# A feed-forward layer's rounding on VectorE: floor from the unrounded row, distance formed on the large constant

## The chip, the cores and the metric

One core of a Trainium2 chip runs the whole model. TensorE (PE) multiplies, VectorE (DVE), ScalarE (ACT) and GpSimd (POOL) work on rows, SyncE issues DMAs. The metric is the device time of one execution in microseconds, the median of several runs.

## The reference, cut to what matters

Four layers follow one another, each an attention block and a feed-forward block that are added to x. The change lies in the feed-forward block of the third layer, which quantises to multiples of 1/256 and replaces gelu by straight lines between 33 points, 0.25 apart:

```python
def float2fix(x, mantissa_bits):
    s = jnp.float32(2.0 ** mantissa_bits)
    q = jnp.round(x * s) / s
    return x + jax.lax.stop_gradient(q - x)

def pwlin_gelu_basic(x, mantissa_bits_in, mantissa_bits_out):
    xq = float2fix(x, mantissa_bits_in)
    y = jnp.interp(xq, _PWL_X, _PWL_Y)          # _PWL_X = linspace(-4, 4, 33)
    y = jnp.where(xq > 4.0, xq, jnp.where(xq < -4.0, jnp.float32(0.0), y))
    return float2fix(y, mantissa_bits_out)

h = jnp.einsum('bsd,df->bsf', x, w1) + b1       # 128 -> 512
h = float2fix(h, MANT_BITS)                     # MANT_BITS = 8
h = pwlin_gelu_basic(h, MANT_BITS, MANT_BITS)
h = float2fix(h, MANT_BITS)
out = jnp.einsum('bsf,fd->bsd', h, w2) + b2
return float2fix(out, MANT_BITS)
```

x has 2 batches of 512 positions by 128 channels. `_PWL_Y` is the exact gelu at the 33 points.

## The kernel before

Everything stays on the chip from one layer to the next. x lies as 128 channels (partitions) by 512 positions for each of two batches b. Each engine has a program written out by hand, and semaphores (`wait_ge`, `then_inc`) are the only tie between the engines. Nothing is scheduled by a tool: an engine takes its instructions in the order in which its block issues them, and a wait holds up all that stands behind it on that engine.

The feed-forward block in question (`ffn2` in the code of each engine) has four hidden parts j of 128 rows for each batch, so eight rows of work, numbered m = 4 b + j, each a tile of 128x512 f32. For one m the steps are:

- TensorE, `ffn2_up` (L1225): w1 times the normalised x into PSUM.
- ScalarE, `ffn2_scaled` (L1638): 256 (h + b1) into the tile `hq(b, j)`.
- VectorE, `quantise(m)` (L2404 to L2417), below.
- ScalarE, `gelus(m)` (L1651, L1652): the exact gelu at both ends of the interval, from `floored(j)`, into `y01(j, 0)` and `y01(j, 1)`.
- VectorE, `interpolate(m)` (L2424 to L2426): the difference of both ends, times the distance `qt(j)`, times -1/64, plus the lower end, into `hq(b, j)`.
- ScalarE, `rounded(m)` (L1645, L1646): times 256, rounded to a whole number.
- TensorE, `ffn2_down` (L1232): w2 times that, four parts summed in PSUM bank 6.
- VectorE, `finish(b)` (L2431, L2434, L2435): bias, rounding, and the sum with x, which the next layer norm reads.

`MAGIC` is 1.5 x 2^23: adding it to a small f32 rounds the sum to a whole number. `MAGIC64` is 64 x `MAGIC`: adding it rounds to a multiple of 64, which is one interval of 0.25 in units of 1/256. `link` (L1785 on) makes VectorE wait for its own instruction before the next, since the next reads its result.

Around these steps stands other work. `quantise(0)` to `quantise(3)` are issued in the attention before (`attention(1)`), between the closing steps of its second batch: `normalise(1, 1)` (L2151), `add_branch` (L1816 reads the projection that TensorE L973 wrote, L1811 adds it to x). `quantise(4)` to `(6)` stand behind `interpolate(3)`, and `quantise(7)` behind `interpolate(4)`. The layer norm of a batch is: centring by TensorE (L601), square on ScalarE (L1337), mean by TensorE (L611), logarithm and exponential on ScalarE (L1345, L1347, with a table load L1331 where gelu tables were in place), and the product on VectorE (`norm_scale`, L1800). One such norm (5, batch 1) feeds `ffn2_up(1)`, and the next (6, batch 0), which waits for `finish(0)`, opens the next attention through `project_q` (L857) and `kv_tables` (L2034). `keep_warm` (L625) are matmuls whose result nobody reads.

On ScalarE the order is: gelus 0 to 2, the square and exponential of norm (5, 1), gelus 3, `ffn2_scaled(1)` for j = 0, 1, rounded 0, `ffn2_scaled(1)` for j = 2, 3, rounded 1, gelus 4, rounded 2 and 3, gelus 5, keys and values of the next attention, rounded 4, gelus 6 and 7, the square and exponential of norm (6, 0), rounded 5 and 6, the queries, rounded 7.

Of the kernel before, what the change touches and what calls it, by code (L numbers as in the profile page):

```python
# [19 lines left out]
MAGIC = 12582912.0  # L20
MAGIC64 = 64 * MAGIC
# [37 lines left out]
def bass_flamingo_gated_layers_kernel(nc, xT, g8, const, l0, att, f0, f1, f2, f3, f3big, rows, am_tok, am_T,  # L59
                  ik_tok, ik_T, mif, mbf_tok, mbf_T, outT):  # L60
    f32, bf16, i32 = mybir.dt.float32, mybir.dt.bfloat16, mybir.dt.int32
    ALU, ACT, AX = mybir.AluOpType, mybir.ActivationFunctionType, mybir.AxisListType
    V, A, P, E = nc.vector, nc.scalar, nc.gpsimd, nc.tensor

    with ExitStack() as ctx:
# [386 lines left out]
        def hq(b, j):  # L452
            if b == 0:
                return arena[:, n_f3 + 4096 + j * T:n_f3 + 4096 + (j + 1) * T]
            return (h_lo[:, 0:2, :].rearrange("p r t -> p (r t)").bitcast(f32),
                    h_lo[:, 2:4, :].rearrange("p r t -> p (r t)").bitcast(f32), hid[:, 1, :], spare)[j]
# [34 lines left out]
        def between(j):  # L491
            return gbc[:, 4 + j % 2, :]

        def qt(j):
            return hi_f32[:, j, :]
# [4 lines left out]
        def y01(j, i):  # L500
            return gbc[:, 2 * j + i, :] if j < 2 else hid2[:, 2 * (j - 2) + i, :]

        def floored(j):
            return gbc[:, 6 + j, :] if j < 2 else hi_f32[:, 2 + j, :]
# [1279 lines left out]
        def _(dve):  # L1784
            def link(ins):  # L1785
                steps["dve"] += 1
                ins.then_inc(dve_step, 1)
                dve.wait_ge(dve_step, steps["dve"])
# [364 lines left out]
            def attention(a):  # L2153
# [52 lines left out]
                if a == 1:  # L2206
                    kv_tables(2, 0)
                    quantise(0)
                    quantise(1)
# [4 lines left out]
                if a == 1:  # L2214
                    quantise(2)
# [188 lines left out]
            def quantise(m):  # L2404


                b, j = m // 4, m % 4
                dve.wait_ge(*h256.after(b, j))
                if m:
                    dve.wait_ge(*q2_ready.after((m - 1) // 4, (m - 1) % 4))  # L2410
                n = hq(b, j)
                link(V.tensor_scalar(n, n, MAGIC, -MAGIC, ALU.add, ALU.add))
                if m >= 4:
                    dve.wait_ge(*gelu2.after(0, m - 4))
                link(V.tensor_scalar(floored(j), n, -31.5, MAGIC64, ALU.add, ALU.add))
                V.scalar_tensor_tensor(qt(j), floored(j), MAGIC64, n, ALU.subtract, ALU.subtract
                                       ).then_inc(q2_ready.sem, 1)  # L2417

            def interpolate(m):
                b, j = m // 4, m % 4  # L2420
                d = between(j)
                dve.wait_ge(*gelu2.after(b, j))
                dve.wait_ge(*q2_ready.after(b, j))
                link(V.tensor_tensor(d, y01(j, 1), y01(j, 0), ALU.subtract))  # L2424
                link(V.tensor_tensor(d, d, qt(j), ALU.mult))
                V.scalar_tensor_tensor(hq(b, j), d, -1.0 / 64, y01(j, 0), ALU.mult, ALU.add).then_inc(sum_ready.sem, 1)  # L2426

            def finish(b, parts=(0, 1)):
# [8 lines left out]
            def ffn2():  # L2437
                for m in range(8):
                    interpolate(m)
                    if m == 1:  # L2440
                        norm_scale(5, 1)
                    if m == 2:
                        overwritten_keys(4)
                    if m == 3:
                        for n in (4, 5, 6):
                            quantise(n)
                    if m == 4:
                        quantise(7)
                        finish(0)
                    if m == 5:  # L2450
                        kv_rest(2, 1)
                    if m == 6:
                        norm_scale(6, 0)
                        kv_tables(2, 1)
                dve.wait_ge(*qf_ready.after(2, 0))
                rest(q_lo, qf, qst_ready.sem)
                finish(1, (0,))
# [138 lines left out]
```

## Time and profile before

| | us |
|---|---|
| median of 3 runs | 596.84 |
| lowest and highest | 596.13, 597.25 |
| the profiled execution, whole | 595.34 |
| its span in the trace | 593.3 |
| VectorE busy in the span | 407.6 (777 instructions) |
| ScalarE busy in the span | 294.2 (503 instructions) |
| TensorE matmuls busy in the span | 538.7 (3022 instructions) |

The span is what the trace covers; the 2.04 us more of the whole lie around it. Busy time of an engine is an average over all stages. The stage of the change runs from about 377 us, where the first `quantise` starts, to about 424 us, where the next attention's first scores are prepared. TensorE's granted clock is 0.995 of full over the whole run.

### The profile page before, as it was taken

The page shows a single profiled execution, that of the slowest core. Times are in us where ns is not written, and L with a number is a line of the kernel's source. Part 1 is how long each engine was busy: PE and PEld are TensorE (multiplying, and loading weights), DVE is VectorE, ACT ScalarE, POOL GpSimd, SP SyncE. Part 2 cuts the span into 40 slices and gives each one's busy share as a digit, 9 for nine tenths or more (in the row PEclk, how much of TensorE's full clock was granted, in tenths as well). Part 3 has the DMA queues.
Part 4 walks back from the last instruction along what each step waited for, and adds up shares of the span by engine and source line. Part 5 has one row for each costly group of instructions (what it writes and reads, how often), then busy time and mean ns, then how long its engine had stood idle before and what let it go on. Part 6 is the DMA issues. An engine that isn't in the chain of part 4 may idle for free.

```text
span 593.3 us, 8101 instructions
## 1 busy us (share of the span) xinstructions
PE 538.7 (91%) x3022; PEld 220.8 (37%) x3048; DVE 407.6 (69%) x777; ACT 294.2 (50%) x503; POOL 37.5 (6%) x55
## 2 busy tenths in 40 slices
PE   8989999888999999999898888978789899999996
PEld 3334444333344443334333333333333233344342
DVE  2987999869562546677777643399676657578667
ACT  3633513264725256444344754598453545654652
POOL 4000000024200000220221000000000000000000
PEclk9999999999999999998999999999999999999999
DMA  6598670085010000000000000000000000000000
GB/s 195 144 224 191 182 214 3 0 311 248 1 32 1 2 0 1 1 1 0 2 1 1 0 1 1 0 1 2 0 1 0 1 2 1 0 1 19 1 1 18
DMA packets 6200, 26.73 MB, mean 45 GB/s; under 512 B 1354, under 2 KB 2922, under 8 KB 4178
## 3 DMA queue, kind: packets, MB, share of 16 engines
q1 hardware_dynamic: 6162, 26.22, 15.3%
q8 instruction: 24, 0.39, 0.3%
q14 instruction: 14, 0.11, 0.1%
HBM read 25.53 MB, written 0.69 MB: 44 GB/s over the span
## 4 chain that ended last, share of the span: by engine, by line
PE 66%; DVE 20%; issue 6%; ACT 5%; DMA 1%; POOL 1%; DVEq 0%; POOLq 0%; ACTq 0%
PE ps L582 4%; PE ps L580 4%; PE ps L690 4%; PE ps L581 4%; PE ps L586 4%; PE ps L955 4%; PE ps L958 3%; PE ps L589 3%; PE ps L587 3%; PE ps L945 3%; DVE early L2108 3%; PE ps L946 3%; PE ps L601 3%; PE ps L611 2%; PE ps L887 2%
## 5 line engine op out<-in xcount | busy, mean ns | idle before, releaser
L1792 DVE TENSOR_TENSOR work<-work 128x512 bf16<-128x512 f32 x96 | 66.4, 697 | 34.9 <-ACT work L1685 25.8
L1685 ACT ACTIVATE work<-ps,f_sb 128x512 f32<-128x512 f32 x64 | 43.5, 687 | 42.7 <-PE ps L582 42.7
L2108 DVE TENSOR_REDUCE early<-ps 128x4 f32<-128x308 f32 x96 | 40.6, 475 | 25.1 <-PE ps L895 17.3
L580 PE MATMUL ps<-xn,arena 128*128 128x512 bf16 x124 | 48.8, 394 | 1.5 <-DVE work L2373 1.2
L582 PE MATMUL ps<-xn,arena 128*128 128x512 bf16 x127 | 49.7, 391 | 0.1
L581 PE MATMUL ps<-xn_lo,arena 128*128 128x512 bf16 x127 | 48.6, 383 | 0.5 <-issue 0.3
L1508 ACT ACTIVATE work<-ps 77x512 f32<-77x512 f32 x64 | 34.4, 587 | 23.0 <-PE ps L946 23.0
L690 PE MATMUL ps<-work,early 78*32 78x512 bf16 x640 | 41.6, 380 | 2.3 <-DVE work L1889 1.9
L625 PE MATMUL ps<-ones_bf 128*128 128x512 bf16 x158 | 39.9, 391 | 1.0 <-POOL ones_bf L1725 1.0
L945 PE MATMUL ps<-work,early 128*77 128x512 bf16 x96 | 37.0, 385 | 3.5 <-ACT work L1492 3.4
L1624 ACT ACTIVATE work<-ps 128x512 f32<-128x512 f32 x32 | 19.0, 597 | 41.8 <-PE ps L582 41.8
L586 PE MATMUL ps<-work,arena 128*128 128x512 bf16 x93 | 36.4, 391 | 2.4 <-DVE work L2317 1.5
L946 PE MATMUL ps<-work,early 128*77 128x512 bf16 x96 | 36.4, 379 | 0.0
L587 PE MATMUL ps<-work,arena 128*128 128x512 bf16 x92 | 35.6, 387 | 0.5 <-issue 0.5
L1743 POOL TENSOR_TENSOR work<-work 128x512 bf16<-128x512 f32 x24 | 25.0, 1040 | 163.2 <-DVE work L2373 137.7
L2373 DVE TENSOR_TENSOR work<-work,ps 128x512 f32<-128x512 f32 x32 | 22.0, 686 | 19.3 <-ACT work L1624 13.8
L589 PE MATMUL ps<-work,arena 128*128 128x512 bf16 x92 | 34.7, 377 | 0.4 <-DVE work L1792 0.2
L1430 ACT ACTIVATE arena<-ps 128x512 f32<-128x512 f32 x20 | 12.0, 598 | 44.5 <-PE ps L690 44.5
L887 PE MATMUL ps<-early,work 128*128 128x308 bf16 x96 | 26.3, 297 | 7.1 <-DVE early L2108 3.9
L1508 ACT ACTIVATE work<-ps,padT 77x512 f32<-77x512 f32 x32 | 20.9, 681 | 16.3 <-PE ps L948 16.3
L1889 DVE TENSOR_SCALAR work<-work,const_sb 78x4096 bf16<-78x4096 bf16 x20 | 25.4, 1274 | 2.9 <-DMA work<-i_rows 2.8
L955 PE MATMUL ps<-work,early 77*32 77x512 f32 x192 | 25.4, 601 | 0.0
(342 smaller groups left out, 991.9 us busy)
## 6 DMA issues: line engine op xcount, KB each, us to landing
work<-i_rows SPq DMA_DIRECT2D x20, 640.0 KB, 6.0
arena<-f3big SPq DMA_DIRECT2D x1, 4096.0 KB, 21.9
arena<-f SPq DMA_DIRECT2D x1, 3076.0 KB, 11.8
f_sb<-f SPq DMA_DIRECT2D x1, 1160.0 KB, 6.5
arena<-att SPq DMA_DIRECT2D x1, 772.5 KB, 7.3
early<-f SPq DMA_DIRECT2D x1, 514.5 KB, 12.6
x<-xT SPq DMA_DIRECT2D x2, 256.0 KB, 3.4
outT<-x SPq DMA_DIRECT2D x2, 256.0 KB, 2.0
```

The costliest lines, as they stand in the source:

```text
L580: E.matmul(out, w, high(r), start=start, stop=False)
L581: E.matmul(out, w, r_rest, start=False, stop=False)
L582: return E.matmul(out, high(w_rest), high(r), start=False, stop=stop)
L586: E.matmul(out, high(w_rest), high(r), start=start, stop=False)
L587: E.matmul(out, w, high(r), start=False, stop=False)
L589: return E.matmul(out, w, r_rest, start=False, stop=stop)
L690: last = E.matmul(out[32 * j:32 * j + 32, :], tab[:, b, v, part, g, q, :], oh[:, n % 2, q * T:(q + 1) * T], start=(part, i) == (0, 0), sto ...
L945: E.matmul(out, kt[:, b, n, :], qs[b][:, n // HG, :], start=True, stop=False)
L946: last = E.matmul(out, sel_shift[:, n, :], shift_hi, start=False, stop=a != 0)
L1508: A.activation(pT[:, n % RING, :], PSQ[(b * H + n) % 3][0:M, :], ACT.Exp, **(dict(bias=padT[:, b:b + 1]) if a == 0 else {})).then_inc(pT_r ...
L1792: ins = V.tensor_tensor(out, src, high(src), ALU.subtract)
L2108: V.tensor_reduce(nmx[:, b, t, HG * g:HG * g + HG], score_bank(b, u)[:, 0:HG * M].rearrange("p (h m) -> p h m", h=HG), AX.X, ALU.max, nega ...
```

## The change

`quantise(m)` had three VectorE instructions. The first rounded `hq` to a whole number in place (L2412), the second took that minus 31.5 and rounded it to a multiple of 64 on top of `MAGIC64` (L2415), and the third formed the exact multiple minus the whole number (L2416). Now there are two. The first takes the unrounded `hq` minus 32 and rounds that to a multiple of 64. The second adds `MAGIC - MAGIC64` and subtracts the unrounded `hq`; its first sum is a multiple of 64 on top of `MAGIC`, so its second rounds the distance to a whole number, and leaves `MAGIC` in it. `interpolate(m)` takes `MAGIC` off again: its middle instruction, a product of two tiles, becomes one that subtracts a constant from one tile and multiplies by the other. The wait for `gelu2` of four parts before, which stood between the first and the second instruction, stands ahead of the first one now.

```diff
             def quantise(m):
                 b, j = m // 4, m % 4
                 dve.wait_ge(*h256.after(b, j))
                 if m:
                     dve.wait_ge(*q2_ready.after((m - 1) // 4, (m - 1) % 4))
-                n = hq(b, j)
-                link(V.tensor_scalar(n, n, MAGIC, -MAGIC, ALU.add, ALU.add))
                 if m >= 4:
                     dve.wait_ge(*gelu2.after(0, m - 4))
-                link(V.tensor_scalar(floored(j), n, -31.5, MAGIC64, ALU.add, ALU.add))
-                V.scalar_tensor_tensor(qt(j), floored(j), MAGIC64, n, ALU.subtract, ALU.subtract
+                link(V.tensor_scalar(floored(j), hq(b, j), -32.0, MAGIC64, ALU.add, ALU.add))
+                V.scalar_tensor_tensor(qt(j), floored(j), MAGIC - MAGIC64, hq(b, j), ALU.add, ALU.subtract
                                        ).then_inc(q2_ready.sem, 1)

             def interpolate(m):
...
                 link(V.tensor_tensor(d, y01(j, 1), y01(j, 0), ALU.subtract))
-                link(V.tensor_tensor(d, d, qt(j), ALU.mult))
+                link(V.scalar_tensor_tensor(d, qt(j), MAGIC, d, ALU.subtract, ALU.mult))
                 V.scalar_tensor_tensor(hq(b, j), d, -1.0 / 64, y01(j, 0), ALU.mult, ALU.add).then_inc(sum_ready.sem, 1)
```

On VectorE, at the end of the attention before, `normalise` (L2151) is followed by `quantise(2)`, the two instructions of `add_branch` and `quantise(3)`. Lines of the kernel after are one or two lower than those of before.

```order
 L2151 TENSOR_TENSOR work<-ps,work 128x512
-L2412 TENSOR_SCALAR arena<-arena 128x512
-L2415 TENSOR_SCALAR arena<-arena 128x512
-L2416 SCALAR_TENSOR_TENSOR arena<-arena 128x512
+L2414 TENSOR_SCALAR arena<-arena 128x512
+L2415 SCALAR_TENSOR_TENSOR arena<-arena 128x512
 L1816 TENSOR_SCALAR y_tmp<-ps,arena 128x512
 L1811 SCALAR_TENSOR_TENSOR x<-y_tmp,tg,x 128x512
```

One instruction fewer stands ahead of L1816, which TensorE's projection releases.

On VectorE, in the second half of the block, `quantise(7)` and `finish(0)` (now L2430, L2433, L2434) stand behind `interpolate(4)`:

```order
+L2423 TENSOR_TENSOR work<-work 128x512
+L2424 SCALAR_TENSOR_TENSOR work<-arena,work 128x512
+L2425 SCALAR_TENSOR_TENSOR work<-work 128x512
+L2414 TENSOR_SCALAR arena<-work 128x512
+L2415 SCALAR_TENSOR_TENSOR arena<-arena,work 128x512
+L2430 TENSOR_SCALAR y_tmp<-ps,b2x 128x512
+L2433 TENSOR_SCALAR y_tmp<-y_tmp,b2x 128x512
+L2434 TENSOR_TENSOR x<-y_tmp,x 128x512
```

Nothing changed its place: VectorE has 569 such rows where it had 577, and the rows of the other engines are the same.

## Rows read from the trace of the kernel before

**Rows 1.** Windows view, 386 to 396 us: us, busy PE, PEld, DVE, ACT, POOL, clock.
```profile
386.00:396.00 10.00, 6.83 (x22) 2.46 (x22) 9.62 (x17) 9.90 (x13) 0.00 (x0) 1.00 0.00 1
```

**Rows 2.** Single-line views: line, engine, count, duration ns min/median/max, starts, shapes.
```profile
L2412 DVE TENSOR_SCALAR arena<-arena x4: 416/422/427, 377.5 to 389.6; 128x512 f32<-128x512 f32 x4
...
L2416 DVE SCALAR_TENSOR_TENSOR arena<-work,arena x2: 693/693/693, 378.4 to 380.2; 128x512 f32<-128x512 f32 x2
...
L2425 DVE TENSOR_TENSOR work<-work,arena x8: 691/691/694, 391.9 to 418.7; 128x512 f32<-128x512 f32 x8
...
L1811 DVE SCALAR_TENSOR_TENSOR x<-y_tmp,tg,x x8: 751/752/969, 97.4 to 492.2; 128x512 f32<-128x512 f32 x8
```

**Rows 3.** VectorE timeline: start us, us, line, output<-inputs, idle before and releaser.
```profile
386.07 0.69 DVE L2151 TENSOR_TENSOR work<-ps,work 128x512 f32<-128x512 f32 x1 [5.21 <-ACT work L1521]
386.68 0.42 DVE L2412 TENSOR_SCALAR arena<-arena 128x512 f32<-128x512 f32 x1
387.13 0.43 DVE L2415 TENSOR_SCALAR arena<-arena 128x512 f32<-128x512 f32 x1
...
388.20 0.75 DVE L1816 TENSOR_SCALAR y_tmp<-ps,arena 128x512 f32<-128x512 f32 x1
...
395.28 0.68 DVE L1800 TENSOR_TENSOR xn<-ps,rstd 128x512 f32<-128x512 f32 x1
...
405.29 0.69 DVE L2424 TENSOR_TENSOR work<-work 128x512 f32<-128x512 f32 x1
...
408.87 0.74 DVE L2431 TENSOR_SCALAR y_tmp<-ps,b2x 128x512 f32<-128x512 f32 x1
...
416.04 0.69 DVE L1800 TENSOR_TENSOR xn<-ps,rstd 128x512 f32<-128x512 f32 x1 [0.73 <-ACT rstd L1347]
```

**Rows 4.** ScalarE timeline, 391 to 421 us.
```profile
391.56 1.28 ACT L1331 ACT_TABLE_LOAD   x1
392.86 0.69 ACT L1345 ACTIVATE rstd<-ps,eps_col 128x512 f32<-128x512 f32 x1
393.58 0.63 ACT L1347 ACTIVATE rstd<-rstd 128x512 f32<-128x512 f32 x1
...
396.15 0.71 ACT L1652 ACTIVATE work<-arena,refl 128x512 f32<-128x512 f32 x1
397.18 0.69 ACT L1638 ACTIVATE work<-ps,b1x 128x512 f32<-128x512 f32 x1 [0.33 <-PE ps L1225]
398.04 0.69 ACT L1638 ACTIVATE work<-ps,b1x 128x512 f32<-128x512 f32 x1 [0.17 <-PE ps L1225]
...
405.20 0.63 ACT L1646 ACTIVATE arena<-arena 128x512 f32<-128x512 f32 x1
...
410.51 0.71 ACT L1652 ACTIVATE work<-arena,refl 128x512 f32<-128x512 f32 x1
412.08 0.60 ACT L1337 ACTIVATE sq<-ps 128x512 f32<-128x512 f32 x1 [0.86 <-PE ps L601]
412.70 1.28 ACT L1331 ACT_TABLE_LOAD   x1
414.66 0.69 ACT L1345 ACTIVATE rstd<-ps,eps_col 128x512 f32<-128x512 f32 x1 [0.68 <-PE ps L611]
...
420.16 0.63 ACT L1645 ACTIVATE work<-work 128x512 f32<-128x512 f32 x1 [1.21 <-DVE work L2426]
```

**Rows 5.** TensorE matmul timeline, 386 to 414 us.
```profile
386.81 1.12 PE L973 MATMUL ps<-work,arena 128*128 128x512 f32 x2 [1.20 <-DVE work L2151]
...
396.02 3.70 PE L1225 MATMUL ps<-xn,early 128*128 128x512 f32 x8 [1.78 <-DVE xn L1800]
...
404.83 2.18 PE L1232 MATMUL ps<-arena,early 128*128 128x512 f32 x4
...
410.92 1.12 PE L601 MATMUL ps<-x,center_w 128*128 128x512 f32 x2 [1.97 <-DVE x L2435]
...
413.60 1.02 PE L611 MATMUL ps<-sq,mean_w 128*128 128x512 f32 x2
```

## The prediction

> **What bounds the kernel now.** I read the chain that ended last first, then the windows, then the timelines of the three engines around the block. Only 377 to 424 us of the 593.3 us span contain an instruction that the change touches, so the question is which wait ends last there. From 386 us both VectorE and ScalarE are nearly full: in 386 to 396 us they are busy for 9.62 and 9.90 of 10 us, at a granted TensorE clock of 1.00, while TensorE has 6.83 us [rows 1]. So the reader should look for two engines in turn, not for one. VectorE runs without a gap from 386.07 us until it waits for ScalarE's L1347 at 416.04 us [rows 3]. ScalarE has five waits in that stretch: two short ones for TensorE's L1225 at 397.18 and 398.04 us, one for L601 at 412.08, one for L611 at 414.66, and last one for VectorE's L2426 at 420.16 [rows 4]. TensorE's own waits all lead back to VectorE: L1225 at 396.02 us waits for the product L1800, L601 at 410.92 us for the sum L2435 [rows 5]. VectorE's instructions therefore set when these waits end, as long as ScalarE's own queue isn't later.
>
> **What is removed and added.** Eight instructions L2412 go, each 422 ns [rows 2]. What one costs on VectorE is the distance from its start to that of the next, 387.13 - 386.68 = 0.45 us [rows 3]; in the later parts it is 0.46 us by the same view. Two of the eight, for m = 0 and 1, start at 377.5 us and 379.25 us and are followed by 5.21 us of idle time that ends with ScalarE's L1521 [rows 3]: they are worth nothing. Six are left, 2.74 us. The floor instruction and the distance keep their form, so I take nothing for them. The middle instruction of `interpolate` changes from a product at 691 ns to a scalar_tensor_tensor with the same two f32 tiles. The nearest row is L2416, which has two f32 SBUF tiles and a constant: 693 ns; the furthest is L1811 with a column as its scalar: 752 ns [rows 2]. I take +2 ns, with +61 ns for the range; below zero nothing speaks for a gain, as it is one more operation on the same operands. The wait for `gelu2` that moves ahead of the floor instruction was met long before (the gelus of batch 0 are over before m = 4 is quantised), and only the floor and the distance stand behind it.
>
> The Trainium skill, "Vector Engine (DVE) Microarchitecture Reference", section "7. Points that are easy to get wrong", speaks against this edit: a scalar_tensor_tensor with two SBUF sources that aren't bf16 runs at half throughput. Were that meant against a plain product, the eight new instructions would be the dear part of the change. L2416 is just such an instruction, and its 693 ns against 691 ns of L2425 don't bear it out [rows 2]; it becomes a rival.
>
> **First half, up to the product of norm (5, 1).** Behind L2151 the saving for m = 2 is 0.45 us, but L1816 reads what TensorE's L973 writes, which ends at 386.81 + 1.12 = 387.93 us [rows 3, 5]. With 0.04 us to pass it on, L1816 can start at 387.97 instead of 388.20: 0.23 us of the 0.45. m = 3 gives its whole 0.45. So L1800 moves from 395.28 to 394.60 us. Its other releaser is ready by then: ScalarE's L1347 ends at 393.58 + 0.63 = 394.21 us [rows 4]. ScalarE's square and logarithm before it are set by its own queue (table loads and six gelus) and stay. L1225 starts 0.68 us earlier, at 395.34 us.
>
> **ScalarE picks this up.** L1652 at 396.15 us lets a next instruction start some 0.61 us later, at 396.76. The first L1638, now at 397.18, then starts at 396.77, and the second, released by TensorE, 0.68 us before 398.04 [rows 4]. Both of its waits are gone, and its queue runs 0.68 us ahead from there. Nothing else in that queue becomes late: the gelus of m = 4 need `quantise(4)`, which itself is 0.68 us or more earlier.
>
> **Second half, up to finish(0).** VectorE gains 3 x 0.46 us more on m = 4 to 6, so L2424 moves from 405.29 to 403.23 us, where its gelus end at about 402.8, and 0.45 us on m = 7. L2431 could thus start 2.51 us earlier, at 406.36 [rows 3]. It reads the last of four parts of L1232. That part follows ScalarE's L1646, which ends at 405.20 + 0.63 us [rows 4], and TensorE's group ends at 404.83 + 2.18 = 407.01 us [rows 5]. With ScalarE 0.68 us ahead this is 406.33, and with 0.04 us it is 406.37. So L2431 gains 2.50 us, by a hair. L601 on TensorE follows: 410.92 - 2.50 = 408.42 us; the nine warming matmuls ahead of it end at about 408.1.
>
> **Norm (6, 0): ScalarE is late next.** L601 would let the square start at 412.08 - 2.50 = 409.58 us. But ScalarE's last gelu stands at 410.51 us now and 409.83 after, and the square can start 0.61 us behind it, at 410.44 [rows 4]. So the square gains 1.64 us, and 0.86 us of VectorE's saving ends here as slack. The table load follows at 411.06 us. After a load the logarithm can start 392.86 - 391.56 = 1.30 us later [rows 4]: 412.36. The mean L611 starts 0.63 us after the square, is over at 411.07 + 1.12 = 412.19, and TensorE's own queue, 2.68 us from L601 to L611 [rows 5], gives 411.10 for its start: no bound. So L1345 moves from 414.66 to 412.36 us: **2.30 us**. In other words, the gain is ScalarE's waits: 0.68, then 412.08 - 411.12 = 0.96, then 0.66.
>
> The Trainium skill, "ScalarE: Activation LUTs", section "What ACT_TABLE_LOAD costs", gives a load of about 1283 ns and a drain of about 1380 ns behind it, 2.66 us for a switch. The load is 1.28 us in the rows too, but the logarithm stands 1.30 us behind its start, with no drain that holds it [rows 4]. By the page L1345 could not start before 413.72 us, and the gain would be 0.94 us.
>
> **From there on.** L1800 moves from 416.04 to 413.74 us, as VectorE would be free 2.51 us earlier than now, about 412.8 [rows 3]. Then follow `kv_tables`, `interpolate(7)`, ScalarE's L1645 at 420.16 us, which waits for VectorE [rows 4], TensorE's last part and the next attention: one chain, each link released by the one before, with no DMA in it. All shift by 2.30 us, less 2 ns here and there. The **sum**: 595.34 - 2.30 = 593.04 us for the profiled execution (span 591.0). That execution is 1.50 us under the median of the runs shown, so against 596.84 the forecast is 594.54, say 594.5 us, 0.39% less. By the bounds: with 61 ns on three new instructions that lie on this path (m = 0, 1 and 7) the gain is 2.12; were ScalarE no bound at all it would be 2.5 to 2.7.
>
> **Rivals.**
> *The norm on ScalarE keeps its length.* If the logarithm stays 414.66 - 412.70 = 1.96 us behind the start of the load, for another reason than L611 [rows 4], or if VectorE's L1800 at 395.28 us doesn't move since something else releases it, the gain is about 1.6 us: 595.2. For it: the profile names a releaser by inference. Against it: the 1.30 us at the other load. The page's drain belongs here, with 595.9.
> *The gain is used up later.* About 175 us follow. If a wait in the next attention or in the last feed-forward block ends on something that doesn't shift, the time stays within 0.7 us of now: 596.2 to 596.9. Against it: the weights were loaded long before, and every wait that I see behind 420 us is for a shifted engine.
> *Slower: the new scalar_tensor_tensor is dear.* Let one take e longer than the product. VectorE has 416.04 - 412.80 = 3.24 us in hand at the second L1800, seven of them stand before it and one behind, so the gain is 3.24 - 8 e once e is over 0.19 us, and none at e = 0.41 us. At double the product's time, e = 0.69 us, the kernel is 2.3 us slower: 599.1. Against it: the 693 ns of L2416, and 752 ns at the worst of its kind's medians [rows 2].
> That the change doesn't take out what it says is as good as excluded: VectorE's program has eight rows fewer, the others' are the same.
>
> **Chances.** The forecast 0.80, the norm that keeps its length 0.08, the gain used up 0.08, the dear instruction 0.04. A measurement of this kernel can tell about 0.2%, or 1.19 us, from no change (the three runs lie within 1.12 us). Faster by more than that, under 595.65: 0.82, the forecast and most of the first rival. Within it: 0.14. Slower: 0.04. The range takes the forecast's bounds (gain 2.1 to 2.7, so 594.1 to 594.7), a scatter of medians of about 0.5 us either way, and the first rival: 593.6 to 595.7.
>
> **What would show it.** Right: L1816 0.2 us after where L2416 lets it, behind L973; L1638 without a wait; ScalarE without a gap from the first gelus to the logarithm of norm (6, 0), so that its waits for L601 and L611 are gone; VectorE with a wait of about 1 us for L1347 before the second L1800, in place of 0.73; the new instruction at 693 ns; a span near 591.0. Wrong: L1345 or the second L1800 less than 2 us earlier against L2151; the new instruction over 0.75 us; any gap that grows behind 425 us; a granted clock under 1.00 in 386 to 424 us.

## The result, and the profile after

The changed kernel takes 594.52 us (median of 20 runs, 592.73 to 598.55) against 597.41 us of the kernel before (20 runs, 596.07 to 603.09). The ratio is 0.9945, with a 95% interval of 0.9925 to 0.9965. Timed once more on another occasion it was 594.34 us against 597.92 us, ratio 0.9936, interval 0.9911 to 0.9962. The ratios compare executions in the fast state alone (the second timing leaves out one of 12 and two of 27) and aren't the quotients of these medians (0.9952 for the first pair). The span in the trace is 590.7 us, where it was 593.3. The granted clock is 1.00 in 386 to 424 us, before and after.

One execution differs from the next by more than the change is worth, since the part of the program up to 386 us isn't equally long in each, so distances are measured from a fixed point ahead of the new code: the start of VectorE's L2151, at 386.07 us before and 385.74 us after. The 0.33 us between these two come from earlier. 0.24 us of them are there by 112 us, long before the first `quantise`. So of the 2.6 us between the spans 0.33 us are not the change's, and 2.3 us are.

VectorE's timeline after, start, duration, line, shapes, idle time before and its releaser, answers to [rows 3]:

```profile
385.74 0.69 DVE L2151 TENSOR_TENSOR work<-ps,work 128x512 f32<-128x512 f32 x1 [6.13 <-ACT work L1521]
386.35 0.42 DVE L2414 TENSOR_SCALAR arena<-arena 128x512 f32<-128x512 f32 x1
386.80 0.69 DVE L2415 SCALAR_TENSOR_TENSOR arena<-arena 128x512 f32<-128x512 f32 x1
387.65 0.75 DVE L1816 TENSOR_SCALAR y_tmp<-ps,arena 128x512 f32<-128x512 f32 x1 [0.15 <-PE ps L973]
...
394.28 0.68 DVE L1800 TENSOR_TENSOR xn<-ps,rstd 128x512 f32<-128x512 f32 x1
...
402.88 0.68 DVE L2423 TENSOR_TENSOR work<-work 128x512 f32<-128x512 f32 x1
...
406.05 0.75 DVE L2430 TENSOR_SCALAR y_tmp<-ps,b2x 128x512 f32<-128x512 f32 x1
...
413.40 0.69 DVE L1800 TENSOR_TENSOR xn<-ps,rstd 128x512 f32<-128x512 f32 x1 [0.89 <-ACT rstd L1347]
```

L2412 is gone, and the distance (now L2415) starts 0.45 us behind the floor (L2414). L1816 stands 387.65 - 385.74 = 1.91 us behind L2151, before it was 2.13: 0.22 us of the 0.45 us are gained, and the row names TensorE's L973 as what it waits for. The product L1800 is at 8.54 us, before 9.21. The next tile of `interpolate`, L2423, is at 17.14 us (19.22 before), and `finish(0)` at 20.31 us (22.80 before), 2.49 us earlier. The second L1800 waits 0.89 us for ScalarE, where it waited 0.73.

ScalarE's timeline after, answers to [rows 4]:

```profile
391.24 1.28 ACT L1331 ACT_TABLE_LOAD   x1
392.53 0.69 ACT L1345 ACTIVATE rstd<-ps,eps_col 128x512 f32<-128x512 f32 x1
...
395.82 0.71 ACT L1652 ACTIVATE work<-arena,refl 128x512 f32<-128x512 f32 x1
396.43 1.29 ACT L1638 ACTIVATE work<-ps,b1x 128x512 f32<-128x512 f32 x2
...
409.51 0.71 ACT L1652 ACTIVATE work<-arena,refl 128x512 f32<-128x512 f32 x1
410.13 0.58 ACT L1337 ACTIVATE sq<-ps 128x512 f32<-128x512 f32 x1
410.72 1.28 ACT L1331 ACT_TABLE_LOAD   x1
412.02 0.69 ACT L1345 ACTIVATE rstd<-ps,eps_col 128x512 f32<-128x512 f32 x1
412.74 0.63 ACT L1347 ACTIVATE rstd<-rstd 128x512 f32<-128x512 f32 x1
...
417.52 0.63 ACT L1645 ACTIVATE work<-work 128x512 f32<-128x512 f32 x1 [1.22 <-DVE work L2425]
```

Both L1638 stand in one row without a wait. The square L1337 follows the last gelu after 0.62 us, the table load follows the square, and the logarithm L1345 stands 1.30 us behind the load. No wait for TensorE is left between 386 and 417 us. Only the wait for VectorE's last `interpolate` stays, 1.22 us long as before.

TensorE's timeline after, answers to [rows 5]:

```profile
395.02 3.70 PE L1225 MATMUL ps<-xn,early 128*128 128x512 f32 x8 [1.11 <-DVE xn L1800]
...
403.83 2.18 PE L1232 MATMUL ps<-arena,early 128*128 128x512 f32 x4
...
408.10 1.13 PE L601 MATMUL ps<-x,center_w 128*128 128x512 f32 x2
...
410.79 1.09 PE L611 MATMUL ps<-sq,mean_w 128*128 128x512 f32 x2
```

L1225 starts 9.28 us behind L2151 (9.95 before), L601 at 22.36 us (24.85 before).

The three lines of the change, from the views of single lines:

```profile
L2414 DVE TENSOR_SCALAR arena<-arena x2: 419/420/422, 386.3 to 389.1; 128x512 f32<-128x512 f32 x2
...
L2415 DVE SCALAR_TENSOR_TENSOR arena<-arena x2: 693/694/694, 386.8 to 389.6; 128x512 f32<-128x512 f32 x2
...
L2424 DVE SCALAR_TENSOR_TENSOR work<-arena,work x8: 691/692/693, 390.9 to 416.1; 128x512 f32<-128x512 f32 x8
```

The scalar_tensor_tensor that took the product's place has a median of 692 ns, the product had 691 [rows 2].

### The profile page after: what moved, and what is told of

It is laid out like the page before. It is cut to its first block, busy times and chain, and to the rows that moved or that the text cites. A ratio compares the mean times of both kernels' runs of the same rounds, so it can differ in the third digit from the quotient of the medians.

```text
span 590.7 us, 8115 instructions
## 1 busy us (share of the span) xinstructions
PE 540.1 (91%) x3048; PEld 220.2 (37%) x3048; DVE 404.3 (68%) x769; ACT 293.8 (50%) x503; POOL 37.5 (6%) x55
## 4 chain that ended last, share of the span: by engine, by line
PE 67%; DVE 17%; ACT 9%; issue 5%; DMA 1%; POOL 1%; DVEq 0%; POOLq 0%; ACTq 0%
PE ps L580 5%; PE ps L582 4%; PE ps L586 4%; PE ps L581 4%; PE ps L690 4%; PE ps L955 4%; PE ps L958 4%; PE ps L587 3%; PE ps L589 3%; PE ps L945 3%; DVE early L2108 3%; PE ps L946 3%; PE ps L601 2%; PE ps L887 2%; PE ps L611 2%
## 5 line engine op out<-in xcount | busy, mean ns | idle before, releaser
L586 PE MATMUL ps<-work,arena 128*128 128x512 bf16 x96 | 37.6, 392 | 2.4 <-DVE work L2317 1.5
L587 PE MATMUL ps<-work,arena 128*128 128x512 bf16 x96 | 37.2, 387 | 0.0
L589 PE MATMUL ps<-work,arena 128*128 128x512 bf16 x96 | 36.2, 377 | 0.2 <-DVE work L1792 0.2
```

The costliest lines, as they stand in the source:

```text
L586: E.matmul(out, high(w_rest), high(r), start=start, stop=False)
L587: E.matmul(out, w, high(r), start=False, stop=False)
L589: return E.matmul(out, w, r_rest, start=False, stop=stop)
```

## The experiments

All distances in the table are in us from the start of L2151. "Logarithm" is L1345 of norm (6, 0), "rounded(7)" the start of ScalarE's last L1645. Each row of the table is one profiled execution; what the kernels are is said below, in turn. The whole times of most are those of single executions (592.8 to 600.0 us) and follow the part ahead of L2151, so the distances are compared. From `rounded(7)` to the end of the span it is 173.1 to 173.2 us in ten of the fourteen; the other four are in the last section.

| kernel | L1225 | centring L601 | square | mean L611 | logarithm | rounded(7) |
|---|---|---|---|---|---|---|
| before | 9.95 | 24.85 | 26.01 | 27.53 | 28.59 | 34.09 |
| changed | 9.28 | 22.36 | 24.39 | 25.05 | 26.28 | 31.78 |
| changed, once more | 9.28 | 22.36 | 24.39 | 25.05 | 26.27 | 31.78 |
| m = 2 to 7 alone | 9.28 | 22.36 | 24.39 | 25.05 | 26.27 | 31.78 |
| m = 0 to 3 alone | 9.28 | 24.53 | 25.69 | 27.22 | 28.28 | 33.78 |
| the same, once more | 9.28 | 24.53 | 25.69 | 27.21 | 28.27 | 33.78 |
| m = 4 to 7 alone | 9.96 | 23.34 | 25.06 | 26.03 | 27.08 | 32.59 |
| plain product | 9.28 | 22.37 | 24.39 | 25.05 | 26.28 | 31.78 |
| one more instruction | 9.28 | 22.77 | 24.38 | 25.45 | 26.51 | 32.01 |
| two more | 9.28 | 23.24 | 24.40 | 25.92 | 26.98 | 32.48 |
| TensorE's order | 9.28 | 22.36 | 24.38 | 25.01 | 26.27 | 31.77 |
| TensorE's order, two more | 9.27 | 23.22 | 24.39 | 25.05 | 26.30 | 31.80 |
| both orders | 9.28 | 22.37 | 23.53 | 24.19 | 25.44 | 30.94 |
| both orders, before | 9.96 | 24.86 | 26.02 | 26.69 | 27.93 | 33.44 |

**Which of the eight count.** Three kernels make the change for some m alone. The condition is `m >= 2`, `m < 4` or `m >= 4`; where it doesn't hold, `quantise` and `interpolate` are those of before.

```diff
             def quantise(m):
...
+                if not (m >= 2):
+                    n = hq(b, j)
+                    link(V.tensor_scalar(n, n, MAGIC, -MAGIC, ALU.add, ALU.add))
+                    if m >= 4:
+                        dve.wait_ge(*gelu2.after(0, m - 4))
+                    link(V.tensor_scalar(floored(j), n, -31.5, MAGIC64, ALU.add, ALU.add))
+                    V.scalar_tensor_tensor(qt(j), floored(j), MAGIC64, n, ALU.subtract, ALU.subtract
+                                           ).then_inc(q2_ready.sem, 1)
+                    return
...
-                link(V.scalar_tensor_tensor(d, qt(j), MAGIC, d, ALU.subtract, ALU.mult))
+                if m >= 2:
+                    link(V.scalar_tensor_tensor(d, qt(j), MAGIC, d, ALU.subtract, ALU.mult))
+                else:
+                    link(V.tensor_tensor(d, d, qt(j), ALU.mult))
```

> The change for m = 2 to 7 alone; quantise(0) and quantise(1) keep three instructions and their interpolate the plain product. Distances are from the start of VectorE's L2151 (near 386 us) to the start of ScalarE's logarithm of norm (6, 0): 28.59 us in the kernel before, 26.28 in the changed one. Theory: m = 0 and 1 lie in front of an idle time of 5 us and are worth nothing, so 26.28 here too, and the idle time ahead of L2151 is about 5.2 us in place of 6.13. Rival, every removed instruction counts: 27.2.

Measured: the logarithm at 26.27 us, `rounded(7)` at 31.78 us, as with all eight, and the idle time ahead of L2151 is 5.21 us where the changed kernel has 6.13. The first two instructions removed become idle time, and nothing else.

> The change for m = 0 to 3 alone. Theory: VectorE reaches the product of norm (5, 1) 0.68 us earlier, ScalarE loses its waits for TensorE's L1225, and all behind shifts by that: distance to the logarithm 28.59 - 0.68 = 27.91 us. Rival, that product is held by ScalarE: 28.6.

> The change for m = 4 to 7 alone. VectorE saves 4 x 0.46 = 1.83 us ahead of finish(0). Theory: ScalarE's queue isn't moved, its square can start no earlier than 0.61 us behind its last gelu, so 0.96 us is gained at the square, the table load then ends 0.66 us sooner against the logarithm: 28.59 - 1.62 = 26.97 us. Rival, VectorE alone sets the end: 28.59 - 1.83 = 26.76.

Measured: 28.28 us for the first half (27.91 expected) and 27.08 us for the second (26.97 expected). L1225 and the square stand where they were expected, 9.28 us in the one and 25.06 us in the other. What is late in both is VectorE, ahead of the first instruction of `quantise(6)`. These are its rows in the kernel with the first half alone:

```profile
405.52 0.69 DVE L2418 SCALAR_TENSOR_TENSOR arena<-work 128x512 f32<-128x512 f32 x1
406.32 0.43 DVE L2414 TENSOR_SCALAR work<-work 128x512 f32<-128x512 f32 x1
...
407.25 0.69 DVE L2418 SCALAR_TENSOR_TENSOR arena<-work 128x512 f32<-128x512 f32 x1
408.40 0.43 DVE L2414 TENSOR_SCALAR work<-work 128x512 f32<-128x512 f32 x1 [0.46 <-DVE arena L2418]
```

L2414 of `quantise(5)`, at 406.32 us, starts 0.11 us after the end of the L2418 in front of it, as such a start does in the kernel before (402.04 - 401.24 - 0.69 us). That of `quantise(6)` starts 0.46 us after, 0.35 us more. In the kernel with the second half alone the same place has 0.44 us. Less the 0.35 us, the centring of the first half would be at 24.18 us, 0.67 us better than before, and the logarithm at 27.93. For the second half L601 would be at 23.00 us and the logarithm, then held by the load again, at 25.06 + 0.59 + 1.30 = 26.95 us (0.59 us from the square to the load, as in that trace). That is arithmetic; for the second half it stays so, the first half was profiled again.

For the second half the logarithm alone doesn't tell the theory from its rival: with a stall of about 0.33 us (0.44 - 0.11) the rival's 26.76 us becomes 27.09 us, and 27.08 was measured. The square tells them apart. In the kernel before it starts 26.01 - 24.85 = 1.16 us behind L601 and waits for it; here L601 at 23.34 us would let it start at 24.50, and it starts at 25.06 us without a wait, directly behind the last gelu. So VectorE alone doesn't set the square. That the logarithm then stands 27.08 - 26.03 = 1.05 us behind L611 is TensorE's queue, which the extra instructions below show.

> The kernel with the change for m = 0 to 3 alone, once more. Its first profile shows the logarithm at 28.28 us where 27.91 was expected, and 0.46 us of idle time ahead of the first instruction of quantise(6), where each other kernel but the one with the second half alone has 0.11. Theory, the stall is that of the particular program at that place: 0.46 us again, 28.28 us. Rival, it is chance of one execution: 0.11 us of idle time, and 27.93 us. Either way 0.35 us is the whole difference to what was expected.

VectorE's row there in the second execution:

```profile
406.35 0.43 DVE L2414 TENSOR_SCALAR work<-work 128x512 f32<-128x512 f32 x1 [0.46 <-DVE arena L2418]
```

The 0.46 us are there again, and the logarithm at 28.27 us. So the stall came back with that program and wasn't chance of one execution. What makes it isn't settled: the kernel with m = 2 to 7 has the same count of instructions ahead of `quantise(6)` and no stall there.

**The price of the new form.** The product is put back, and the large constant stays in the distance.

```diff
-                link(V.scalar_tensor_tensor(d, qt(j), MAGIC, d, ALU.subtract, ALU.mult))
+                link(V.tensor_tensor(d, d, qt(j), ALU.mult))
```

> The changed kernel with the plain product put back in interpolate: the subtraction of the large constant is left out. Theory: 692 ns against 691 ns, so three instructions on the path give nothing that shows, 26.28 us to the logarithm, within 0.03. Rival, the three-operand form is dearer: more than 0.1 us less.

Measured: 26.28 and 31.78 us, nothing to two digits. The rival in which this instruction is dear has fallen. So has the rule of the Trainium skill (page "Vector Engine (DVE) Microarchitecture Reference", "7. Points that are easy to get wrong") for these shapes, in so far as it is held against a plain product of the same f32 tiles: 692 ns against 691.

**How much VectorE has to spare.** One or two instructions of 0.46 us are added behind `quantise(6)`; each copies a free tile onto itself.

```diff
                         for n in (4, 5, 6):
                             quantise(n)
+                        for n in range(2):
+                            link(V.tensor_scalar(between(1), between(1), 1.0, 0.0, ALU.mult, ALU.add))
```

> The changed kernel with one more VectorE instruction of 0.46 us, a copy of a free tile onto itself, behind quantise(6). It delays finish(0) by 0.46 us. Theory A, only ScalarE's queue is the bound, and VectorE has 0.8 us to spare: distance from L2151 to the logarithm of norm (6, 0) stays 26.28 us. Theory B, TensorE's own queue from the centring L601 to the mean L611 (2.69 us) is nearly as late as ScalarE's table load (0.10 us between them): 26.28 + 0.36 = 26.64 us.

> Two such instructions, 0.92 us. Theory A: the square is 0.06 us later, so 26.34 us. Theory B: 26.28 + 0.82 = 27.10 us.

Measured: 26.51 us with one, 26.98 us with two. The square doesn't move (24.38, 24.40), so ScalarE's queue holds it as expected; but the mean moves, and the logarithm with it. ScalarE's and TensorE's rows with two more:

```profile
410.27 0.60 ACT L1337 ACTIVATE sq<-ps 128x512 f32<-128x512 f32 x1
410.88 1.28 ACT L1331 ACT_TABLE_LOAD   x1
412.85 0.69 ACT L1345 ACTIVATE rstd<-ps,eps_col 128x512 f32<-128x512 f32 x1 [0.68 <-PE ps L611]
```

```profile
409.11 1.12 PE L601 MATMUL ps<-x,center_w 128*128 128x512 f32 x2 [1.02 <-DVE x L2434]
...
411.79 1.02 PE L611 MATMUL ps<-sq,mean_w 128*128 128x512 f32 x2
```

The logarithm waits 0.68 us for L611 again, and L611 stands 2.68 us behind L601, with `ffn2_down(1, 0)` and four warming matmuls between them. Theory B holds, with sizes a little under it: 0.23 in place of 0.36, 0.70 in place of 0.82. 0.06 us are covered since L2430 waited that long for TensorE anyway (406.05 - 405.38 - 0.61; the matmuls L1232 end at 403.83 + 2.18 = 406.01), and the distance between both bounds is 0.17 us: L1345 starts 1.06 us behind the start of L611 when it waits for it (26.51 - 25.45), so in the changed kernel it could start at 25.05 + 1.06 = 26.11, and starts at 26.28.

**Taking TensorE's queue out of the way.** The first part of `ffn2_down(1)` moves behind `project_q`.

```diff
                 norm_center(6, 0)
-                ffn2_down(1, 0)
                 keep_warm(4, 4)
                 norm_var(6, 0)
                 kv_spread(2, 1)
-                keep_warm(4, 0)
+                keep_warm(6, 0)
                 project_q(2, 0)
+                ffn2_down(1, 0)
```

> The changed kernel with TensorE's ffn2_down(1, 0) moved behind project_q, and two more warming matmuls in its place later, so that the mean L611 has 0.86 us less ahead of it in TensorE's queue. ScalarE's order as it is. Theory: ScalarE's queue and its table load still hold the logarithm: 26.28 us, unchanged. Rival, TensorE's queue is the bound: up to 0.86 us less.

> The same with the two extra VectorE instructions of 0.92 us. Both theories of the one with them alone say about 26.3 here, since TensorE's queue is out of the way: the square 0.06 us later, 26.34 us. If it is 27.1 as without the move (by theory B), VectorE itself delays the logarithm in another way.

Measured: 26.27 us without the extra instructions, and 26.30 us with both. The first shows that TensorE's queue isn't the bound of the changed kernel: with 0.86 us less in it nothing moves. The second shows that it is the next one, since the same two instructions cost 0.70 us with it in the way and 0.03 us without.

**Taking ScalarE's queue out of the way.** `rounded(4)`, two activations of together 1.19 us, moves behind the exponential, with TensorE's move, in the changed kernel and in the one before.

```diff
                 kv_prepare(2, 1)
-                rounded(4)
                 gelus(6)
                 gelus(7)
                 norm_square(6, 0)
                 norm_rstd(6, 0, tables=True)
+                rounded(4)
```

> The changed kernel once more, timed on the same chip as the two below: 2.3 us under the kernel before (0.9961), 26.28 us from L2151 to the logarithm of norm (6, 0).

> The changed kernel with ScalarE's rounded(4) moved behind the exponential of norm (6, 0), and TensorE's ffn2_down(1, 0) moved behind project_q. Theory, ScalarE's queue is the bound of the changed kernel: the square starts 0.86 us earlier, now released by L601, the logarithm at 26.28 - 0.85 = 25.43 us, VectorE is free for its product just in time, and the whole kernel gains 0.85 us more, 3.15 us under the kernel before (0.9947). Rival, another wait takes over: no more than 0.3 us.

> The same two moves made in the kernel before. There the square waits for L601, which doesn't move, so only the wait for the mean L611 goes: the logarithm at 28.59 - 0.66 = 27.93 us, and the kernel is 0.66 us faster than before (0.9989). Rival, the moves are worth as much without the change as with it: 0.85 us.

Measured: with the change the logarithm goes to 25.44 us and `rounded(7)` to 30.94, 0.84 us less; without it to 27.93 and 33.44, 0.65 us less. The ratios to the kernel before are 0.9936 (0.9911 to 0.9962) for the changed kernel, 0.9923 (0.9894 to 0.9952) with the moves, and 0.9977 (0.9941 to 1.0013) for the moves in the kernel before. Their intervals overlap; the traces tell them apart, the times don't. ScalarE's rows with both moves and the change:

```profile
410.25 0.60 ACT L1337 ACTIVATE sq<-ps 128x512 f32<-128x512 f32 x1 [0.23 <-PE ps L601]
410.86 1.28 ACT L1331 ACT_TABLE_LOAD   x1
412.16 0.69 ACT L1345 ACTIVATE rstd<-ps,eps_col 128x512 f32<-128x512 f32 x1
...
417.66 0.63 ACT L1645 ACTIVATE work<-work 128x512 f32<-128x512 f32 x1
```

and with the moves in the kernel before:

```profile
411.85 0.60 ACT L1337 ACTIVATE sq<-ps 128x512 f32<-128x512 f32 x1 [1.76 <-PE ps L601]
412.47 1.28 ACT L1331 ACT_TABLE_LOAD   x1
413.76 0.69 ACT L1345 ACTIVATE rstd<-ps,eps_col 128x512 f32<-128x512 f32 x1
```

In the first the square waits 0.23 us for L601, and not for ScalarE's queue any more. In the second it waits 1.76 us, where the kernel before waits 0.86 us [rows 4]: ScalarE was early there already, and work taken off its queue only makes the wait longer; what is gained is the wait for L611, and so comes from TensorE's move. That is the order of bounds that the forecast rests on, seen from both sides. `rounded(4)` costs nothing in its new place because the last L1645 had waited 1.22 us for VectorE there, and the two activations take 1.19 us: with both moves that wait is gone, and so is VectorE's wait for L1347 ahead of the second L1800. The changed kernel with both moves has the lowest median, 593.2 us, and the shortest way to `rounded(7)` in the trace, 30.94 us.

## Why the prediction was right, and the step that missed

The forecast was 594.5 us, the measured median is 594.52. The saving against the runs of before is larger, 2.89 us by the medians and 3.3 us by the ratio (0.0055 x 597.41), with 2.1 us at the lower end of its interval; the traces give 2.31. The forecast is worked out against a median of 596.84 from 3 runs, which 20 runs put at 597.41. The start was 0.57 us too low and the saving 0.59 us smaller than between the medians, and the two cancel: the last tenths of the agreement are luck. The mechanism doesn't rest on them; its steps are read from the traces.

- *Two of eight instructions are worth nothing.* Shown by the kernel with m = 2 to 7.
- *0.23 us of the 0.45 us for m = 2.* 0.22 us, with a wait of 0.15 us for L973.
- *0.68 us at the first L1800, taken over by ScalarE.* 0.67 us, and both waits for L1225 are gone.
- *2.50 us at finish(0), where VectorE is ready a hair before TensorE.* 2.49 us, and a gap of 0.06 us ahead of L2430.
- *The square gains 1.64 us, the logarithm 2.30.* 1.62 and 2.31 us. That ScalarE's queue is what holds the square is shown by the moved `rounded(4)`.
- *1.30 us from the load to the logarithm.* It is 1.30 us in the changed kernel, and 1.29 to 1.30 in the kernels with TensorE's order changed. A drain of 1380 ns behind the load, as the Trainium skill (page "ScalarE: Activation LUTs", "What ACT_TABLE_LOAD costs") has it, would put the logarithm at 27.6 us (410.72 + 2.66 - 385.74, an estimate from the page's figures); the traces don't agree with it here.
- *The later 175 us shift as a whole.* From `rounded(7)` to the end of the span it is 593.3 - 420.16 = 173.1 us before and 590.7 - 417.52 = 173.2 us after. Four other executions, with and without the change, are longer there, each with a lower granted clock (last section).

One step missed, though it didn't enter the sum: "0.86 us of VectorE's saving ends here as slack". By the prediction's own figures TensorE's queue lets L611 start at 411.10 us, and the logarithm stands 414.66 - 413.60 = 1.06 us behind L611 where it waits for it [rows 4, 5]. That is 412.16 us, only 0.20 us ahead of the 412.36 it forecast; it called this no bound and still counted the slack at the square. What can be lost at `finish(0)` at no cost is 0.06 + 0.17 = 0.23 us, as the extra instructions show. Beyond it each tenth arrives at the logarithm in full (0.47 us more, from 26.51 to 26.98, for the second instruction). The price of the slower rival leans on that step. Five of the eight new instructions stand ahead of `finish(0)`; up to e = 0.19 us longer each, the prediction charged only those for m = 0, 1 and 7, 3 e = 0.57 us. With 0.23 us of slack the loss is 5 e - 0.23 for the five and e for the last, 0.91 us at e = 0.19. The point from which it would be slower stays near 0.4 us. This is arithmetic, since at 692 ns against 691 the case didn't arise.

The two rivals in which the gain is smaller fell: the first L1800 wasn't released by another engine, and nothing behind 424 us took anything back in the two traces compared.

## What to carry to other kernels

Where two engines hand a row to and fro, take the waits of the engine that is late next and add them up. As long as the first engine has saved at least that much by each of them, and no third queue is later, the gain is their sum, here 0.68, 0.96 and 0.66 us, and not the time of the instructions that were removed, 8 x 0.46 us. Measure them from start to start: the idle times that the profile prints for these four waits, 0.33, 0.17, 0.86 and 0.68 us [rows 4], add up to only 2.04, since an activation that follows another without a wait starts before the other's end (a gelu is 0.71 us long and the next starts 0.61 us behind its start). Then look how far away the next bound is in each queue, also in that of an engine that isn't late. Moving `rounded(4)` behind the chain, together with the `ffn2_down(1, 0)` that reads it, gave 0.84 us with the change and 0.65 us without it, and it fitted by a hair: 1.19 us of work into a wait of 1.22.

## What the runs showed that wasn't expected

Two programs that differ from the others only in which m have three instructions show 0.35 us more ahead of one VectorE instruction, at the same place, and one of them again in a second execution. Its cause stays open. A forecast in tenths of a microsecond has that much uncertainty from the code alone.

Single executions of nearly the same program lie 7 us apart in their span (590.9 and 598.0 us). 2.0 us of that are the part of the change that the second leaves out, with the stall of 0.35 us (31.78 and 33.78 us at `rounded(7)`). About 5 us stand ahead of the changed code: L2151 starts at 385.94 us in the one and at 391.03 us in the other. 0.5 us of them are there at the logarithm near 104 us, 3.6 us at the next one, near 130 us, and 5.0 us at the square near 151 us. In the slower one TensorE's granted clock is 0.83 between 110 and 130 us:

```profile
110.00:130.00 20.00, 17.25 (x64) 7.49 (x62) 12.12 (x41) 5.15 (x10) 3.02 (x8) 0.83 0.42 157
```

In the faster one, and in the profiled execution of the kernel before, it was 1.00 in the same stretch.

The same is seen behind the changed code. In four of the fourteen executions ("changed, once more", "plain product", "m = 4 to 7 alone" and "both orders, before") the part from `rounded(7)` to the end takes 173.9, 174.0, 174.1 and 174.4 us in place of 173.1 to 173.2. In these four the granted clock is 0.91 in the stretch from 40 to 60 us behind `rounded(7)`, and 1.00 in the other ten. The delay arises there: up to a VectorE L1800 at 15.86 us all fourteen agree within 0.02 us, and at an L1811 near 51 us the four are 0.8 to 1.3 us later. They are executions with and without the change, so a saving of 2.3 us is read from distances within the block, or from many executions.
